# Edge rows kept with their scores in a four-layer graph network on one core

## The edit

A maximum pass stores the whole gathered row, 144 numbers with the scores in front, in one contiguous run for each partition and group, to a new DRAM tensor. The copy of the scores to `es` and `es` itself are gone. An attention pass loads 144 numbers for each edge (576 KB a group instead of 512) and reads both scores and features from the loaded rows; its exponents wait for the load of their group.

```diff
@@ stage_edge_max
-                            sp.dma_start(kv[:, bass.ds(2 * i + q, 1), :].rearrange("p g (t f) -> p (g t) f", t=GT),
-                                         ga.rows[:, q, :, SC:SC + D]).then_inc(s_st[q].sem, 16)
+                            sp.dma_start(kv[:, bass.ds(2 * i + q, 1), :].rearrange("p g f -> p (g f)"),
+                                         ga.rows[:, q].rearrange("p t f -> p (t f)")).then_inc(s_st[q].sem, 16)
...
-                        act.copy(parts16[:, q], ga.rows[:, q, :, 0:SC])
-                        act.copy(score[:, bass.ds(g * GT, GT), :], ga.rows[:, q, :, 0:HEADS]).then_inc(s_se.sem, 1)
+                        act.copy(parts16[:, q], ga.rows[:, q, :, 0:SC]).then_inc(s_se.sem, 1)
@@ stage_attend
-        rows, landed = f32(ctx, nc, "rows", [P, 2, GT, D]), 16
+        rows, landed = f32(ctx, nc, "rows", [P, 2, GT, SC + D]), 16
...
-                def exponents(g, q, first):
+                def exponents(i, g, q, first):
+
+                    dve.wait_ge(s_row[GU * q].sem, s_row[GU * q].at(landed * (i + 1)))
                     dve.wait_ge(s_em.sem, s_em.at(g + 1))
...
-                    dve.tensor_tensor(y[:, q], ad[:, q, :, 0:HEADS], score[:, bass.ds(g * GT, GT), :], ALU.add).then_inc(s_c.sem, 1)
+                    dve.tensor_tensor(y[:, q], ad[:, q, :, 0:HEADS], rows[:, q, :, 0:HEADS], ALU.add).then_inc(s_c.sem, 1)
...
-                                                               rows[:, q, j, :].unsqueeze(1).to_broadcast([P, DH, D]),
+                                                               rows[:, q, j, SC:SC + D].unsqueeze(1).to_broadcast([P, DH, D]),
...
-                                exponents(g + 1, 1 - q, first and q == 0)
+                                exponents(i + q, g + 1, 1 - q, first and q == 0)
@@ build
+             "edges_d": nc.dram_tensor("edge_rows_scores", (GROUPS * P, GT * (SC + D)), F32).ap(),
```

More of the change, by code:

```diff
@@ L1518, in stage_score_table, with stage_edge_max @@
         s_dve.close(n[0]), s_st.close(16)
-def stage_edge_max(p, k, a, score, mx, table, kept=None):
+def stage_edge_max(p, k, a, mx, table, kept=None):
     nc, d = p.nc, p.d
@@ L1698, in stage_shift, with stage_attend @@
             s_var.close(1), s_std.close(1)
-def stage_attend(p, k, score, adm, acc, kept, wide, loads=()):
+def stage_attend(p, k, adm, acc, kept, wide, loads=()):
     nc = p.nc
@@ L1842, in body @@
                                     for h in range(DH, HEADS):
-                                        last_i = act.activation(wr[:, v, t, h * D:(h + 1) * D], rows[:, q, j, :], ACT.Copy,
+                                        last_i = act.activation(wr[:, v, t, h * D:(h + 1) * D], rows[:, q, j, SC:SC + D], ACT.Copy,
                                                                 scale=w[:, q, j, h:h + 1])
@@ L1939, in add @@
                     dve.tensor_tensor(a, a, pa[x % 2][:, 0:n], ALU.add).then_inc(s_acc.sem, 1)
-                exponents(0, 0, True)
+                exponents(0, 0, 0, True)
                 def body(i, first, last):
@@ L1963, in body @@
                                     last_i = dve.tensor_tensor(wr[:, q, j, 0:W].rearrange("p (h f) -> p h f", h=HEADS),
-                                                               rows[:, q, j, :].rearrange("p (h f) -> p h f", h=HEADS),
+                                                               rows[:, q, j, SC:SC + D].rearrange("p (h f) -> p h f", h=HEADS),
                                                                w[:, q, j, :].unsqueeze(2).to_broadcast([P, HEADS, D // HEADS]), ALU.mult)
@@ L2052, in layer_attention @@
         with ExitStack() as c2:
-            es = f32(c2, nc, "es", [P, TILES, HEADS])
             with ExitStack() as c3:
@@ L2058, in layer_attention @@
                 stage_attention_constants(p, a)
-                stage_edge_max(p, k, a, es, mx, d["t_both"], d["edge_rows"])
+                stage_edge_max(p, k, a, mx, d["t_both"], k["edges_d"])
             stage_shift(p, k, sc[:, 1], mx, adm, sc[:, 0], xw, acc)
-            stage_attend(p, k, es, adm, acc, d["edge_rows"], False)
+            stage_attend(p, k, adm, acc, k["edges_d"], False)
         with ExitStack() as c2:
@@ L2087, in layer_attention_gru @@
         with ExitStack() as c1:
-            es = f32(c1, nc, "es", [P, TILES, HEADS])
             sc = f32(c1, nc, "sc", [P, NB, 2 * HEADS])
@@ L2102, in layer_attention_gru @@
                 stage_attention_constants(p, a)
-                stage_edge_max(p, k, a, es, mx, d["t_both"], d["edge_rows"])
+                stage_edge_max(p, k, a, mx, d["t_both"], k["edges_d"])
             stage_shift(p, k, sc[:, :, HEADS:2 * HEADS], mx, adm, acc=acc)
-            stage_attend(p, k, es, adm, acc, d["edge_rows"], True, round_loads(gru, k["fold3_d"][:, 0:HEADS * G3].rearrange("p (h g) -> p h g", h=HEADS),
+            stage_attend(p, k, adm, acc, k["edges_d"], True, round_loads(gru, k["fold3_d"][:, 0:HEADS * G3].rearrange("p (h g) -> p h g", h=HEADS),
                          d["whh3_t"], d["L3_gnn_b_ih"], d["L3_gnn_b_hh"]))
```

## The program it belongs to

```python
e = leaky_relu(a_s[src] + a_d[dst], 0.2)          # a score for each edge and head
m = segment_max(e, dst, num_segments=n)           # the maximum pass
e = exp(e - m[dst])
denom = segment_sum(e, dst, num_segments=n)       # the attention pass: both sums
agg = segment_sum(feat[src] * e, dst, num_segments=n)
```

## The kernel as it stood

| | |
|---|---|
| time, median of 3 (lowest to highest) | 8729.4 us (8728.16 to 8736.9) |
| first maximum pass, 4777 to 5826 us: busy PE / DVE / ACT / POOL | 635.74 / 688.40 / 42.09 / 803.26 us |
| narrow attention pass, 5866 to 6440 us: busy PE / DVE / ACT / POOL | 403.41 / 398.24 / 236.24 / 0 us |
| second maximum pass, 6525 to 7582 us: busy PE / DVE / ACT / POOL | 642.47 / 693.90 / 42.09 / 801.77 us |
| wide attention pass, 7620 to 8590 us: busy PE / DVE / ACT / POOL | 840.66 / 702.57 / 610.88 / 114.31 us |
| gathers of both maximum passes on POOL, 1,664 | 1659.4 us busy, 513.0 us idle before them, of it 493.3 us issue |
| loads of rows, narrow pass | 100 issued from 5891.5 to 6399.5 us: one in 5.13 us |
| loads of rows, wide pass | 101 issued from 7634.1 to 8576.2 us: one in 9.42 us |

### Profiler output for the unedited kernel

One profiled execution on the slowest core, in us unless ns is written; L12 is line 12 of the kernel. 1 busy time (PEld: TensorE's weight loads), 2 busy tenths in 40 slices (PEclk: granted clock), 3 DMA queues, 4 the chain that ended last, 5 costly groups with the idle time before them and its releaser, 6 DMA issues. The chain is left out here.

```text
span 8726.0 us, 126594 instructions
## 1 busy us (share of the span) xinstructions
PE 5366.1 (61%) x26770; PEld 3293.2 (38%) x26771; DVE 4837.9 (55%) x10468; ACT 2125.6 (24%) x4878; POOL 5004.2 (57%) x5374
## 2 busy tenths in 40 slices
PE   3000055555688887888884566657746666588888
PEld 1000044444566665666662111125531111133334
DVE  6333233333555555555554666666656666677775
ACT  1000044444222222222221000004420000166663
POOL 5777777777477772777751777760027777511110
PEclk9555566666899998999996766669976666699999
DMA  5111044444456562656640444434534444333331
GB/s 220 33 32 31 29 138 137 137 138 136 130 176 178 177 176 89 179 176 179 179 124 25 107 108 107 107 104 152 154 89 105 108 107 107 102 111 111 114 111 45
DMA packets 670137, 1040.09 MB, mean 119 GB/s; under 512 B 122515, under 2 KB 392120, under 8 KB 669016
## 3 DMA queue, kind: packets, MB, share of 16 engines
q1 hardware_dynamic: 481240, 607.55, 22.3%
q0 software_dynamic: 184768, 416.45, 18.3%
q10 hardware_dynamic: 4032, 15.08, 0.4%
HBM read 784.46 MB, written 254.15 MB: 119 GB/s over the span
## 5 line engine op out<-in xcount | busy, mean ns | idle before, releaser
L696 POOL DMA_INDIRECT rows<-t_mlp,src x1664 | 1597.0, 960 | 722.0 <-issue 388.2
L696 POOL DMA_INDIRECT rows<-t_both,src x1664 | 1659.4, 997 | 513.0 <-issue 493.3
L1633 DVE TENSOR_REDUCE tmax<-vb 128x4 f32<-128x1024 f32 x832 | 1016.6, 1222 | 744.6 <-PE vb L1601 739.8
L1600 PE MATMUL vb<-masked,away 128*128 128x512 bf16 x1664 | 921.3, 554 | 423.2 <-DVE spread L1614 411.0
L1063 DVE TENSOR_TENSOR hs<-pp,rows 128x512 f32<-128x512 f32 x832 | 574.7, 691 | 994.9 <-DMA rows<-t_mlp,src 938.9
L696 POOL DMA_INDIRECT rows<-t_rel,hw x832 | 855.9, 1029 | 264.6 <-issue 239.2
L485 POOL DMA_INDIRECT sorted_records<-rec,idx x782 | 772.4, 988 | 305.3 <-issue 238.1
L1601 PE MATMUL vb<-spread,tile 128*128 128x512 bf16 x1664 | 918.2, 552 | 0.0
L1901 PE MATMUL pa<-wr,oh 128*128 128x512 f32 x1664 | 829.9, 640 | 134.2 <-ACT wr L1843 126.3
L997 ACT ACTIVATE h<-hs 128x512 f32<-128x512 f32 x832 | 524.9, 631 | 1590.6 <-DVE hs L1063 1419.8
L1008 PE MATMUL pa<-h,oh 128*128 128x257 f32 x3328 | 886.5, 390 | 5.2 <-ACT h L997 5.2
(11 more groups left out here) (275 smaller groups left out, 8073.3 us busy)
## 6 DMA issues: line engine op xcount, KB each, us to landing
edge_rows<-rows SPq DMA_DIRECT2D x208, 512.0 KB
rows<-edge_rows SPq DMA_DIRECT2D x208, 512.0 KB, 3.7
oht<-turned_onehots SPq DMA_DIRECT2D x312, 256.0 KB, 3.8
at<-attr_t SPq DMA_DIRECT2D x416, 156.0 KB
oh<-onehots SPq DMA_DIRECT2D x208, 256.0 KB, 3.1
at<-attr_t SPq DMA_DIRECT2D x416, 78.0 KB
onehots<-oh SPq DMA_DIRECT2D x104, 256.0 KB, 2.0
turned_onehots<-oht SPq DMA_DIRECT2D x104, 256.0 KB, 2.1
```

The costliest lines, as they stand in the source:

```text
L696: pool.indirect_dma_start(out=self.rows[:, slot // GU, 2 * (slot % GU) + t, :], out_offset=None, in_=self.table, in_offset=bass.IndirectOf ...
L1600: pe.matmul(o, away[:, q, j, :], a["masked"][:].rearrange("p h e -> p (h e)"), start=True, stop=False)
L1633: dve.tensor_reduce(tmax[:, v, :], vb[:, 2 * (v % 2):2 * (v % 2) + 2, :].rearrange("p t (h e) -> p h t e", h=HEADS), AX.XY, ALU.max).then_ ...
```

## A guess before measuring

Gathering was taken to bound the maximum passes, and VectorE's wait for loaded rows to slow the attention passes: 8729 + 52 (narrow) + 83 (wide) = 8864, say 8865 us. Range 8785 to 8935 us.

## On the chip

New time over old: 1.0141, so slower.

| | before | after |
|---|---|---|
| time, median of 4 (lowest to highest) | 8728.78 us (8726.04 to 8736.9) | 8855.79 us (8838.73 to 8862.59) |
| ratio to before, 95% interval | | 1.0141 (1.0123 to 1.0159) |
| profiled execution: time, span | 8727.74, 8726.0 us | 8850.13, 8848.4 us |
| maximum passes, first store issued to last | 1071.4 and 1073.8 us | 1071.0 and 1067.3 us |
| narrow pass, one load to the next | 5.13 us | 5.61 us |

The change makes the kernel 127 us slower. The intervals of the loads after are (6452.0 - 5890.6) / 100 and (8697.9 - 7670.4) / 101. Times 104 groups, the two differences give (0.48 + 0.75) x 104 = 128 us. The profiled executions are 122 us apart, and the maximum passes were 7 us shorter in the one after, so the attention passes account for the whole loss, and the maximum passes for none.

A forecast was written before the change was run, and what follows sets the result against it.

The forecast's parts named there:

- The maximum passes gain nothing: Two maximum passes: GpSimd's successive gathers set the pace, so no gain beyond a microsecond at their ends.
- the store holds nothing up: Maximum passes: neither the store nor the second ScalarE copy delays GpSimd's gathers; ScalarE idles 868.3 of 900 us.
- The narrow pass: Narrow attention pass: the next load waits for the scaling, closing a loop of 5.64 us against 5.13, 52 us in all.
- The added bytes: Narrow attention pass: an eighth more bytes in each load lengthens its landing from 3.6 to 4.05 us.
- The wide pass: Wide attention pass: reduction 1.0 to 1.5 us late per group; after some TensorE slack, 0.8 x 104 = 83 us.
- The way to no loss: Attention passes: contiguous transfers land early enough, other engines' slack absorbs the later reduction, about 8728 us; within 0.2% chance 0.08.

## Afterwards

### Why the prediction was right

The main cause of the 127 us is that the change makes VectorE wait for the loaded rows earlier in the group than it did. The wait put alone into the kernel before, with nothing else changed, cost 1.45% (1.28 to 1.62), where the whole change cost 1.41% (1.23 to 1.59). The changed kernel with its wide rows but with the scores read from SBUF again was back at the time before (ratio 1.0006).

- *The maximum passes gain nothing, because gathering sets their pace.* Right. From the first store to the last they took 1071.4 and 1073.8 us before, 1071.0 and 1067.3 after. The kernel that only added the wait, with the old store and copy, took 1066.3 and 1068.7, so the few microseconds between them are not the change's. The store's transfers became cheaper, the copy of 0.21 us is gone, and GpSimd's gathers, the limit here, took a median of 945 ns each before and 947 and 946 after. That the store holds nothing up was not quite so: 43 of the 1,664 gathers waited for a store before, 13.1 us in all, and 6 after, 1.8 us. The passes' time does not show it, for the kernel that only added the wait had 16.1 us of these waits and its passes were the shortest of the three.
- *The narrow pass: load, landing and the work up to the next load form a loop of 5.64 us where there were 5.13, 52 us in all.* Right in mechanism and size: 5.61 us, 0.48 x 104 = 50 us. Over the 68 groups in the timeline whose reduction waited for the rows, it began 3.93 us after the load on average (3.85 was forecast), and the next load came 1.67 us after that (1.79 was forecast). Two small misses nearly cancel, 0.08 us too little up to the reduction and 0.12 us too much behind it. The added bytes, which the forecast allowed for, are worth up to 0.20 us, for with the wait alone and the narrower rows the groups that waited had 3.73 us to the reduction. The 0.12 us it did not have: the addition of the scores starts 0.39 us after the reduction's start where it was 0.52, for the scores no longer stand at an address in SBUF that VectorE computes for each group, in an operation of 75 ns that the kernels with `es` show and the changed one lacks. The group shown before the forecast was an unusual one: its reduction began 3.64 us after the load and its period was 5.43 us, where 98 groups averaged 3.33 and 5.12. The forecast compared its loop with the average period, so this did no harm. A lower clock of TensorE, which it did not foresee, is a small part: the 47 groups whose granted clock was 1.00 throughout took 5.56 us on average, 0.44 us more than before, so little of the loss came with it.
- *The wide pass: 1.0 to 1.5 us late, of which 0.8 us a group is not absorbed, 83 us in all.* Right in mechanism: over 84 groups the reduction began 4.60 us after the load on average, where it had been 3.18, so it was 1.42 us later against the load, and the group became 0.75 us longer, 78 us in all. The chain was the one named: reduction, scaling, addition, then TensorE, which waited for the addition before the last unit, 53.9 us in 89 groups, where it had not waited for it before. How much of the lateness is absorbed was the least certain term, a choice without a row of its own; that it came out only 0.05 us too high is in part luck.
- *The way to no loss, contiguous transfers that land early enough.* It did not happen: the median landing became longer, 3.7 and 4.6 us where it was 3.6 and 4.1.

The runs give the slack that the forecast had to guess. The addition of the scores stands behind both the wait and the reduction; how late it began against its load, beside the kernel before, is compared here with how much longer the group became, for the whole change, the wait alone, and the wait moved behind the reduction (averages from the timelines, 5900 to 6400 and 7700 to 8500 us). In the narrow pass it was late by 0.48, 0.47 and 0.05 us, and the group longer by 0.49, 0.47 and 0.06: nothing is absorbed. In the wide pass it was late by 1.29, 1.25 and 1.00 us, and the group longer by 0.77, 0.68 and 0.52: about 0.5 us is absorbed each time.

The Trainium skill, "DMA: Bandwidth & Descriptors", section "Rules for kernel authors", says to issue a transfer early, compute, and wait on its semaphore late. This case agrees from both sides: with nothing changed but an earlier wait for the same load the kernel took 8839.59 us, 121.5 us more than the kernel before in the same rounds (8718.05 us), and in the changed kernel the wait moved behind one reduction left a loss of 48 us instead of 127.

### What to carry to other kernels

A buffer that is loaded ahead has a slack, from the landing of the load to the first instruction that waits for it; before another reader is moved into that buffer, read from the timeline where this reader stands and whether the landing has happened by then. If the new reader stands ahead of the work that frees a buffer for the next load, a late landing closes a loop: the period becomes landing time plus the work from the wait to the next load. In the narrow pass that sum forecast 5.64 us and 5.61 were measured. Where another engine's work stands between the wait and the next load, as in the wide pass, its slack comes off first, here about 0.5 us. When the wait can't be avoided, put it right ahead of the one instruction that needs the data.

### What the runs showed of the hardware

TensorE's clock fell in the narrow pass. The view of windows, 5900 to 6400 us and 7700 to 8500 us (length, busy time with counts of PE, PEld, DVE, ACT and POOL, granted clock, share and rate of DMA), gives, for the narrow pass before, then for both passes after:

```profile
5900.00:6400.00 500.00, 378.26 (x3131) 293.61 (x3131) 344.99 (x1562) 219.93 (x293) 0.00 (x0) 1.00 0.50 153
...
5900.00:6400.00 500.00, 380.96 (x2859) 309.86 (x2858) 315.46 (x1425) 203.43 (x267) 0.00 (x0) 0.86 0.47 152
7700.00:8500.00 800.00, 652.43 (x2521) 273.06 (x2519) 526.89 (x1573) 474.55 (x1415) 92.65 (x314) 1.00 0.34 110
```

The granted clock was 1.00 in both stretches before, and the narrow pass after, at 0.86, has parts at 1.2 GHz: the granted clock was 0.50 from 6116 to 6122 us, and eight transposes took 0.62 us at 6114.77 and 1.06 us at 6120.73. TensorE had stood idle for 0.58 us up to 6115.97, waiting for VectorE. But its longest wait for VectorE in this stretch was 0.9 us before and after alike, so no single gap explains the fall, and what does is not shown. The wait alone gave 0.85, the wait moved behind the reduction 0.99, and the wide rows without the wait 0.99. So the lower clock came with the wait ahead of the reduction. It did not lengthen the loop much: the 47 groups after with a granted clock of 1.00 took 5.56 us on average, all 89 took 5.61. In 21 of them the reduction waited for TensorE instead of the rows, and they took 5.64 us. What a lower clock would cost without the wait was not tried.

The store of whole rows is cheaper than that of their features although it has an eighth more bytes. It lands in a median of 2.8 us, where the old store in pieces of 512 bytes, seen in the run with the wait alone, took 3.6 us. The packets of the queue fell from 481,240 to 294,872, and SyncE was occupied for 0.34 us with an issue instead of 0.55. None of it can be seen in the time of these passes, which differs by several microseconds between runs: gathering sets their pace, and ScalarE waited for gathered rows for 877.3 of 900 us.
